# Context rows in contiguous runs per partition, and the first weights issued by ScalarE

## The chip, the cores and the metric

One Trainium2 chip, 8 cores. Each core runs the same program on one element of the batch; nothing is exchanged between cores. The time is device microseconds of the slowest core. Engines are named as in the profile: PE (TensorE), DVE (VectorE), ACT (ScalarE), POOL (GpSimd), SP (SyncE, which here only issues DMAs).

## What is computed

Per batch element, with x of 64 x 256, a context of 1601 x 192, 16 heads of 64, all in float32:

```python
x = x + cross_attention(layernorm(x), context)   # q = x Wq, k = context Wk, v = context Wv, softmax over 1601 keys, Wo, bo
x = x + selective_scan(layernorm(x))             # rmsnorm, 64 states, a scan in chunks of 64 tokens, output projection
x = x + linear(fp6_quantized(x), fp6_quantized(weight)) + bias
```

The softmax is over all keys, and its result is a sum over keys, so the order in which keys are numbered doesn't enter, as long as scores and values use the same one.

## The kernel before

The attention is computed with the key weights folded into the queries: each query, projected by Wq (`project_q`, L1296), is multiplied with Wk (`project_qk`, L1310) and then with the context itself, so that neither keys nor values are made for 1601 rows. The probabilities times the raw context rows give a 192-wide result per query, which goes through Wv and Wo.

The 1601 context rows are cut into 13 tiles of 128 keys (the last holds 65), and these into four groups of 4, 3, 3 and 3 tiles (`GROUPS`, L33). SP loads group g into the tile `raw` (128 partitions x 13 tiles x 192; in the profile `bcr`, whose memory it shares). In `load_rows` (L492) partition p of tile k gets row 128 k + p:

```python
src = ctx_d[k0 * P:(k0 + full) * P, :].rearrange("(k p) d -> p k d", k=full)
sp_.dma_start(raw[:, k0:k0 + full, :], src).then_inc(s_raw[g], 16)
```

so each row of 768 B lies by itself in HBM, as seen from one partition. The last 65 rows come by a DMA of their own (L498). Two engines use `raw`. POOL copies it into `rows` as a high and a low float32r part (L568, L572), for the product with the probabilities. TensorE turns each tile (`turn_columns`, L1270, transposes at L1282 and L1286) into PSUM, from where ACT (L720, L722) and DVE (L965, L971) make the split columns `ct`, for the scores.

The start is written out by hand. SP issues in this order (L490 to L525): x, rows of group 0, first query weights (`wq[:, 0]`, L507), first key weights (`wk[:, 0]`, L508), rows of group 1, second query weights (L510), rows of groups 2 and 3, second key weights (L513), the remaining query and key weights, and then what is needed later. It waits for nothing until L529. `wq_d` and `wk_d` are declared as [4, 128, 2, 256], so one partition's part of one of the four pieces is 2 KB in one run; in the profile their tiles are called `decay`. ACT begins with the load of its function table (L694), then waits for the variance of x from DVE (L697) and runs a logarithm and an exponential (L698, L699) for the layer norm. DVE normalizes x by L946. TensorE runs 22 warm-up passes on an identity (L1268), turns x (L1291), turns group 0, and goes on with

```python
project_q(0)
project_qk(0)
turn_columns(1)
project_q(1)
turn_columns(2)
```

(L1572 to L1576). Then come the tiles of 128 (query, head) pairs, eight in all. For the first, scores of group 0 (L1345 to L1355), the turning of group 3, scores of group 1 and `project_qk(1)` (L1327, its second appearance in the trace), and so on; from the second tile on the transposes of the probabilities (L1366) and the products with `rows` (L1385, L1387) lie between the scores. The scan and the last layer follow, on all engines.

Of the kernel before, what the change touches and what calls it, by code (L numbers as in the profile page):

```python
# [14 lines left out]
P = 128  # L15
# [126 lines left out]
def build_program():  # L142
    nc = bass.Bass("TRN2", target_bir_lowering=False)

    def din(name, shape):
        return nc.dram_tensor(name, shape, F32, kind="ExternalInput").ap()

    x_d = din("x", [NQ, DM])
    ctx_d = din("ctx", [NK, DC])
    din("ctxT", [P + 2 * DT, NK])  # L150
    wq_d, wk_d = din("wq", [QGROUPS, P, 2, 256]), din("wk", [QGROUPS, P, 2, 256])
# [13 lines left out]
    def sem(name):  # L165
        return es.enter_context(nc.semaphore(name))
# [36 lines left out]


    NMAX = max(n for _, n in PARTS)
    rc, yT = sb("rc", [P, 2, NQ]), sb("yT", [P, 2, NQ])
    sq, ve = sb("sq", [P, 2, NMAX]), sb("ve", [P, 2, NMAX])
    rlog, rguess, rnew = (sb(n, [P, 2, NMAX]) for n in ("rlog", "rguess", "rnew"))
    per_part = [(f"_part{p}", n) for p, (_, n) in enumerate(PARTS)]
    rs = [sb("rs" + i, [P, 2, n]) for i, n in per_part]  # L210
    bc = [sb("bc" + i, [P, n]) for i, n in per_part]
# [6 lines left out]
    rms0 = sb("rms_part0", [P, PARTS[0][1]])  # L218

    decay_buf = [sb(f"decay{p}", [P, 2 * STATE * n]) for p, (_, n) in enumerate(PARTS)]  # L220
    state_buf = [sb(f"state{p}", [P, 2 * STATE * n]) for p, (_, n) in enumerate(PARTS)]
    bcr_buf = sb("bcr", [P, 2 * STATE * NMAX])
# [35 lines left out]
    wq = decay_buf[0][:, 0:2048].rearrange("p (j k c) -> p j k c", j=QGROUPS, k=2)  # L258
    wk = decay_buf[1][:, 0:2048].rearrange("p (j m c) -> p j m c", j=QGROUPS, m=2)
# [32 lines left out]
    s_wq = [sem(f"wq_loaded{j}") for j in range(QGROUPS)]  # L292
    s_wk = [sem(f"wk_loaded{j}") for j in range(QGROUPS)]
# [50 lines left out]
    def linker(eng, s):  # L344


        count = [0]

        def mark(ins):
            count[0] += 1  # L350
            ins.then_inc(s, 1)

        def sync():
            eng.wait_ge(s, count[0])

        def sync_but(n):
            eng.wait_ge(s, count[0] - n)

        def link(ins):
            mark(ins)  # L360
            sync()
        return mark, sync, link, sync_but
# [122 lines left out]
    with es, nc.Block() as block:  # L485

        @block.sync
        def _(sp_):

            sp_.dma_start(x0[:], x_d).then_inc(s_x, 16)  # L490

            def load_rows(g):  # L492
                k0, n = GROUPS[g]
                full = n if k0 + n < KT else n - 1
                src = ctx_d[k0 * P:(k0 + full) * P, :].rearrange("(k p) d -> p k d", k=full)
                sp_.dma_start(raw[:, k0:k0 + full, :], src).then_inc(s_raw[g], 16)
                if full < n:
                    sp_.dma_start(raw[0:KLAST, KT - 1, :], ctx_d[(KT - 1) * P:NK, :]).then_inc(s_raw[g], 16)  # L498

            def load_residual():  # L500
                sp_.dma_start(xb[:], x_d).then_inc(s_xb, 16)
                for dst, src in ((bo_r[:], bo_d.partition_broadcast(NQ)), (cols[:], cols_d),
                                 (bias_r[:], fb_d.partition_broadcast(NQ))):
                    sp_.dma_start(dst, src).then_inc(s_vec, 16)

            load_rows(0)
            sp_.dma_start(wq[:, 0], wq_d[0]).then_inc(s_wq[0], 16)  # L507
            sp_.dma_start(wk[:, 0], wk_d[0]).then_inc(s_wk[0], 16)  # L508
            load_rows(1)
            sp_.dma_start(wq[:, 1], wq_d[1]).then_inc(s_wq[1], 16)  # L510
            load_rows(2)
            load_rows(3)
            sp_.dma_start(wk[:, 1], wk_d[1]).then_inc(s_wk[1], 16)  # L513
            for j in range(2, QGROUPS):
                sp_.dma_start(wq[:, j], wq_d[j]).then_inc(s_wq[j], 16)
            for j in range(2, QGROUPS):
                sp_.dma_start(wk[:, j], wk_d[j]).then_inc(s_wk[j], 16)
            load_residual()
            sp_.dma_start(wo[:], wo_d).then_inc(s_wo, 16)
            sp_.dma_start(wv_a[:], wv_d[0:P, :]).then_inc(s_wv, 16)  # L520
            sp_.dma_start(wv_b[:], wv_d[P:DC, :]).then_inc(s_wv, 16)
            for dst, src in ((negA[:], negA_d), (xp_dt, xp_dt_d), (dtwT[:], dtwT_d), (xpT[:, :, 0:STATE], xpT_d[:, :, 0:STATE]),
                             (xpT[:, :, P:STATE + P], xpT_d[:, :, STATE:P]), (opT[:], opT_d)):
                sp_.dma_start(dst, src).then_inc(s_small, 16)
            sp_.dma_start(fw[:], fw_d.rearrange("p h d -> p (h d)")).then_inc(s_fw, 16)  # L525

            for p, (q0, n) in enumerate(PARTS):

                sp_.wait_ge(s_bc, p + 1)  # L529
                mine = bc_scratch[P * q0:P * (q0 + n)]  # L530
                sp_.dma_start(mine.rearrange("(s q) -> s q", q=n)[STATE:P], bc[p][STATE:P, :]).then_inc(s_bcst, 16)
                sp_.wait_ge(s_rowL, NG)
                sp_.wait_ge(s_qp, QGROUPS)
                sp_.wait_ge(s_wdt_mm, 1)
                if p == LAST:
                    sp_.wait_ge(s_scores, NG * TILES)
                sp_.wait_ge(s_bcst, 16 * (p + 1))
                for k in range(BC_LOADS):
                    states = slice(STATE // BC_LOADS * k, STATE // BC_LOADS * (k + 1))
                    src = mine.rearrange("(w s q) -> w s q", w=2, q=n)[1, states]  # L540
                    sp_.dma_start(bcr[p][:, 1, states], src.partition_broadcast(P)).then_inc(s_cr[p][k], 16)
            sp_.wait_ge(s_sum, 1)
            sp_.dma_start(out_d, out_sb[:]).then_inc(s_out, 16)
            sp_.wait_ge(s_out, 16)
# [146 lines left out]
        @block.scalar  # L691
        def _(act):
            mark, sync, link, _ = linker(act, s_ach)
            nc.scalar.preload_act_table_set("natural_log_exp_and_others")  # L694


# [1025 lines left out]
```

## Time and profile before

| what | us |
|---|---|
| median of 3 runs | 153.74 |
| lowest and highest run | 153.37, 155.68 |
| span of the profiled execution, slowest core (core 4) | 153.3 |
| spans of its other cores | 150.7 to 152.0 |

The span runs from the first to the last instruction of a core. The profiled execution has no other time than its span; the lowest run lies 0.1 us above it. Lines such as L1282 are lines of the kernel. `MATMUL` rows on PE are matmuls and transposes alike, `DMA_DIRECT2D` rows on SPq are issues, which end before the data has arrived. A bracket at the end of a row gives the idle time of the engine before it and what ended it. The granted clock is a share of 2.4 GHz; 0.5 is the lower level, 1.2 GHz.

### The profile page before, as it was taken

The page shows a single profiled execution, that of the slowest core. Times are in us where ns is not written, and L with a number is a line of the kernel's source. Part 1 is how long each engine was busy: PE and PEld are TensorE (multiplying, and loading weights), DVE is VectorE, ACT ScalarE, POOL GpSimd, SP SyncE. Part 2 cuts the span into 40 slices and gives each one's busy share as a digit, 9 for nine tenths or more (in the row PEclk, how much of TensorE's full clock was granted, in tenths as well). Part 3 has the DMA queues.
Part 4 walks back from the last instruction along what each step waited for, and adds up shares of the span by engine and source line. Part 5 has one row for each costly group of instructions (what it writes and reads, how often), then busy time and mean ns, then how long its engine had stood idle before and what let it go on. Part 6 is the DMA issues. An engine that isn't in the chain of part 4 may idle for free.

```text
span 153.3 us, 3566 instructions; the slowest of 8 cores (150.7 to 153.3 us)
## 1 busy us (share of the span) xinstructions
PE 139.2 (91%) x995; PEld 124.7 (81%) x995; DVE 98.2 (64%) x230; ACT 70.6 (46%) x192; POOL 62.3 (41%) x91
## 2 busy tenths in 40 slices
PE   5884999999799999999999999999998969989882
PEld 5774898999599999999999998999787948758660
DVE  1344575869945745836847855948957568997661
ACT  3153327555163853354356365669311577930010
POOL 5284830004400020000020739999456799990000
PEclk9999599999999999999999999999999999999997
DMA  2999999300000000000000017000000017000000
GB/s 57 238 269 282 161 285 235 94 0 4 0 0 0 4 2 0 6 0 2 0 4 0 0 27 253 0 0 9 0 0 0 4 14 264 0 0 6 0 0 17
DMA packets 5536, 8.58 MB, mean 56 GB/s; under 512 B 1325, under 2 KB 3406, under 8 KB 5390
## 3 DMA queue, kind: packets, MB, share of 16 engines
q1 hardware_dynamic: 5518, 8.36, 20.6%
q8 instruction: 9, 0.15, 0.4%
q14 instruction: 9, 0.07, 0.2%
HBM read 8.28 MB, written 0.08 MB: 55 GB/s over the span
## 4 chain that ended last, share of the span: by engine, by line
PE 70%; DVE 7%; DMA 6%; issue 5%; POOL 5%; SPq 2%; ACT 2%; DVEq 0%; POOLq 0%; ACTq 0%
PE bank L1385 12%; PE bank L1366 8%; DMA bcr<-ctx 6%; PE bank L1387 6%; PE bank L1539 6%; PE bank L1436 4%; PE bank L1345 4%; PE bank L1348 4%; PE bank L1354 4%; PE bank L1351 4%; PE bank L1355 4%; POOL decay L429 3%; PE bank L1327 2%; PE bank L1419 2%; PE bank L1422 2%
## 5 line engine op out<-in xcount | busy, mean ns | idle before, releaser
L1385 PE MATMUL bank<-rows,ptH 128*128 128x386 f32 (+1 forms) x104 | 34.1, 378 | 0.0
L736 ACT ACTIVATE ptH<-bank 128x384 fp32r<-128x384 f32 (+1 forms) x32 | 16.4, 519 | 24.8 <-PE bank L1366 24.7
L1387 PE MATMUL bank<-rows,ptL 128*128 128x194 f32 (+1 forms) x104 | 26.2, 252 | 0.0
L977 DVE TENSOR_REDUCE cmax<-bank 128x1 f32<-128x384 f32 (+2 forms) x32 | 18.1, 567 | 11.6 <-PE bank L1355 11.5
L988 DVE TENSOR_TENSOR ptL<-bank,ptH 128x384 fp32r<-128x384 f32 (+1 forms) x32 | 18.7, 586 | 9.3 <-ACT ptH L736 9.2
L1097 DVE TENSOR_TENSOR_SCAN state<-decay,bank 128x512 f32<-128x512 f32 x16 | 18.6, 1202 | 3.2 <-PE bank L1517 2.0
L1387 PEld LDWEIGHTS bank<-rows,ptL 128*128 128x128 f32 (+1 forms) x104 | 19.9, 191 | 0.0
L1385 PEld LDWEIGHTS bank<-rows,ptH 128*128 128x128 f32 (+1 forms) x104 | 19.6, 189 | 0.2
L728 ACT ACTIVATE prob<-bank,nmax 128x384 f32<-128x384 f32 (+2 forms) x32 | 17.3, 591 | 2.0 <-DVE nmax L981 1.9
L1366 PE MATMUL bank<-ident,prob 128*128 128x128 f32 (+1 forms) x104 | 16.6, 276 | 0.9 <-DVE ptL L988 0.9
L1539 PE MATMUL bank<-decay,ident 128*128 128x256 f32 x62 | 16.3, 392 | 1.0 <-POOL decay L666 0.7
L1366 PEld LDWEIGHTS bank<-ident,prob 128*128 128x128 f32 (+1 forms) x104 | 12.5, 140 | 3.1 <-issue 1.5
L429 POOL TENSOR_TENSOR decay<-dt_part,negA 128x496 f32<-128x496 f32 x14 | 14.6, 1053 | 0.0
L1539 PEld LDWEIGHTS bank<-decay,ident 128*128 128x128 f32 x62 | 10.8, 190 | 3.4 <-issue 2.4
L1345 PE MATMUL bank<-ct,qpH 128*128 128x384 f32 (+2 forms) x32 | 13.2, 413 | 0.1
L666 POOL TENSOR_TENSOR decay<-state,bcr 128x512 f32<-128x512 f32 x8 | 10.0, 1276 | 5.8 <-DVE state L1097 5.8
L1348 PE MATMUL bank<-ct,qpH 128*128 128x384 f32 (+2 forms) x32 | 11.3, 355 | 0.0
L1354 PE MATMUL bank<-ct,qpH 128*128 128x384 f32 (+2 forms) x32 | 11.3, 352 | 0.0
L1351 PE MATMUL bank<-ct,qpL 128*128 128x384 f32 (+2 forms) x32 | 11.3, 352 | 0.0
L1355 PE MATMUL bank<-ct,qpL 128*128 128x384 f32 (+2 forms) x32 | 11.2, 351 | 0.0
L608 POOL TENSOR_TENSOR xw_part<-rc,cols_s 128x64 f32<-128x64 f32 x1 | 0.6, 605 | 24.4 <-DVE sq L1019 24.4
L594 POOL TENSOR_TENSOR wo_s<-wo_s,wo_mean 128x1024 f32<-128x1024 f32 x2 | 3.8, 1894 | 15.7 <-DVE wo_mean L1215 15.7
(257 smaller groups left out, 276.1 us busy)
## 6 DMA issues: line engine op xcount, KB each, us to landing
decay<-wq SPq DMA_DIRECT2D x4, 256.0 KB, 7.7
decay<-wk SPq DMA_DIRECT2D x4, 256.0 KB, 7.7
wo_s<-wo SPq DMA_DIRECT2D x1, 1024.0 KB, 12.3
bcr<-bc_scratch SPq DMA_DIRECT2D x2, 512.0 KB, 5.0
ct<-bc_scratch SPq DMA_DIRECT2D x2, 512.0 KB, 4.8
bcr<-ctx SPq DMA_DIRECT2D x2, 288.0 KB, 8.1
wv_a<-wv SPq DMA_DIRECT2D x1, 512.0 KB, 10.6
bcr<-ctx SPq DMA_DIRECT2D x1, 384.0 KB, 5.1
```

The costliest lines, as they stand in the source:

```text
L429: return eng.tensor_tensor(dA[p][:, h, s, 1:], dt_[p][:, h, 1:].unsqueeze(1).broadcast_to([P, NS[p], n]), negA[:, h, s].unsqueeze(2).broad ...
L977: ins = dve.tensor_reduce(cmax[:, t % 2, c:c + 1], bank[c][:, 0:n], AX.X, ALU.max)
L988: dve.tensor_tensor(ptL[i % PT_BUFS][:, 0:n, :], pt_of(t, g)[:, 0:n * P].rearrange("p (n q) -> p n q", n=n), ptH[i % PT_BUFS][:, 0:n, :].b ...
L1097: dve.tensor_tensor_scan(out=flat, data0=dA[p][:, h, s, :].rearrange("p s q -> p (s q)"), data1=u_ps[p][i][:], initial=0.0, op0=ALU.mult, ...
L1345: pe.matmul(o, H[0], ctH[:, keys], start=True, stop=False)
L1348: pe.matmul(o, H[0], ctL[:, keys], start=False, stop=False)
L1351: pe.matmul(o, L[0], ctH[:, keys], start=False, stop=False)
L1354: pe.matmul(o, H[1], ctT[:, keys], start=False, stop=False)
L1366: last = pe.transpose(pt_of(t, g)[0:m, k * P:k * P + P], prob[:, (k0 + k) * P:(k0 + k) * P + m], ident[:])
L1385: pe.matmul(o_of(t)[:, 0:RW], ptH[i % PT_BUFS][0:m, k, :], rows[0:m, k0 + k, :], start=k0 + k == 0, stop=False)
L1387: last = pe.matmul(o_of(t)[:, 0:RH], ptL[i % PT_BUFS][0:m, k, :], rows[0:m, k0 + k, 0:RH], start=False, stop=k0 + k == KT - 1)
L1539: last = pe.matmul(red_ps[p][h], ident[:], dA[p][:, h, s0:s0 + per], start=i == half[0] and s0 == s.start, stop=i == half[-1] and s0 + per ...
```

## The change

Row p k + j of a group (k tiles) goes to partition p, tile j, where before row 128 j + p did: each partition reads k neighbouring rows, 3072 B in group 0, 2304 B in groups 1 and 2, and 1536 B in group 3, whose last 65 rows are loaded as before. All that uses `raw` is unchanged, so the keys have another order inside a group, the same in `rows` and in `ct`. The first query and key weights are issued by ACT, ahead of its table load, in place of SP.

```diff
@@ load_rows, SyncE
-                src = ctx_d[k0 * P:(k0 + full) * P, :].rearrange("(k p) d -> p k d", k=full)
+                src = ctx_d[k0 * P:(k0 + full) * P, :].rearrange("(p k) d -> p k d", k=full)
@@ SyncE
             load_rows(0)
-            sp_.dma_start(wq[:, 0], wq_d[0]).then_inc(s_wq[0], 16)
-            sp_.dma_start(wk[:, 0], wk_d[0]).then_inc(s_wk[0], 16)
             load_rows(1)
@@ ScalarE
             mark, sync, link, _ = linker(act, s_ach)
+            act.dma_start(wq[:, 0], wq_d[0]).then_inc(s_wq[0], 16)
+            act.dma_start(wk[:, 0], wk_d[0]).then_inc(s_wk[0], 16)
             nc.scalar.preload_act_table_set("natural_log_exp_and_others")
```

## Rows read from the trace of the kernel before

**Rows 1.** Cores: span and mean granted clock.
```profile
core 4: 153.3 us, clock 0.984
core 5: 152.0 us, clock 0.997
core 6: 151.1 us, clock 0.998
```
**Rows 2.** Page of core 4: 40 slices of the span in tenths, and packets.
```profile
PEclk9999599999999999999999999999999999999997
DMA  2999999300000000000000017000000017000000
...
DMA packets 5536, 8.58 MB, mean 56 GB/s; under 512 B 1325, under 2 KB 3406, under 8 KB 5390
```
**Rows 3.** Chain that ended last, core 4: start us, us, what.
```profile
4.33 9.69 DMA bcr<-ctx
...
14.25 0.52 PE bank L1282 x3
...
19.32 0.89 PE bank L1327 x8
```
**Rows 4.** Windows, core 4: stretch, length, busy us by engine, PEclk, DMA share, GB/s.
```profile
12.10:14.20 2.10, 0.04 (x1) 0.00 (x0) 1.31 (x3) 0.27 (x1) 0.07 (x1) 1.00 0.89 273
14.20:19.30 5.10, 5.05 (x24) 4.47 (x25) 2.09 (x5) 1.73 (x4) 4.42 (x7) 0.67 0.92 192
```
**Rows 5.** Timeline of PE, core 5: start us, us, line, operation, tiles.
```profile
8.00 0.63 PE L1282 MATMUL bank<-ident,bcr 128*128 128x128 f32 x4 [0.66 <-DMA bcr<-ctx]
...
14.44 0.52 PE L1282 MATMUL bank<-ident,bcr 128*128 128x128 f32 x3 [1.09 <-DMA bcr<-ctx]
...
17.79 1.05 PE L1327 MATMUL bank<-bcr,decay 128*128 128x128 f32 x8
```
**Rows 6.** Timeline of PE, core 6.
```profile
7.23 0.66 PE L1282 MATMUL bank<-ident,bcr 128*128 128x128 f32 x4
...
12.55 0.52 PE L1282 MATMUL bank<-ident,bcr 128*128 128x128 f32 x3
...
17.01 1.05 PE L1327 MATMUL bank<-bcr,decay 128*128 128x128 f32 x8
```
**Rows 7.** Windows, core 4: DMA share and GB/s are the last two columns.
```profile
2.40:2.90 0.50, 0.50 (x5) 0.50 (x4) 0.00 (x0) 0.00 (x0) 0.50 (x2) 1.00 0.44 131
2.90:4.30 1.40, 1.40 (x8) 1.40 (x8) 0.74 (x3) 0.00 (x0) 0.43 (x1) 1.00 0.81 179
...
6.00:10.00 4.00, 2.75 (x23) 2.54 (x23) 1.76 (x4) 1.62 (x4) 2.59 (x3) 1.00 1.01 304
...
91.30:94.30 3.00, 3.00 (x22) 2.73 (x21) 1.39 (x3) 1.82 (x4) 2.27 (x4) 1.00 0.98 294
```
**Rows 8.** Timeline of SP's DMA issues, core 4.
```profile
1.69 0.56 SPq L496 DMA_DIRECT2D bcr<-ctx  x1
2.30 0.51 SPq L507 DMA_DIRECT2D decay<-wq  x1
2.85 0.43 SPq L508 DMA_DIRECT2D decay<-wk  x1
3.32 0.43 SPq L496 DMA_DIRECT2D bcr<-ctx  x1
...
4.33 1.69 SPq L496 DMA_DIRECT2D bcr<-ctx  x2
```
**Rows 9.** Timeline of ACT, core 4.
```profile
1.05 1.28 ACT L694 ACT_TABLE_LOAD   x1 [1.05 <-PEq L143]
4.36 0.20 ACT L698 ACTIVATE x0log<-ve 64x1 f32<-64x1 f32 x1 [2.02 <-DVE ve L936]
```
**Rows 10.** Timeline of all engines, core 5.
```profile
5.81 0.40 DVE L946 TENSOR_SCALAR x<-x,mv,x0rs 64x256 f32<-64x256 f32 x1
...
6.87 0.47 PE L1291 MATMUL bank<-ident,x 64*128 64x64 f32 x2
```

## The prediction

> **What bounds the kernel now.** I read the cores first: the time is that of the slowest core, core 4 with 153.3 us; core 5 follows with 152.0 and the others lie lower, core 6 at 151.1 [rows 1]. Core 4 also has the lowest mean clock. So the first question is not what TensorE does for 150 us but what makes one core later than the next. The page's slices of core 4 answer half of it: one slice in forty, the fifth, has a granted clock of about half, and the 16 DMA engines are at nine tenths or more through the slices from 4 to 27 us [rows 2]. The chain of waits shows the other half. Its longest piece by far near the start is the context load that was issued at 4.33 us and landed 9.69 us later; only then do the transposes of the third key group (L1282) begin, at 14.25 us, and from there TensorE hardly pauses until the second query-key product (L1327) at 19.32 us [rows 3]. The windows show why that stretch is long on core 4: from 12.10 to 14.20 us TensorE does next to nothing (0.04 us), and in the 5.10 us behind it the mean granted clock is 0.67, that is, part of it at the lower level, 1.2 GHz [rows 4].
>
> The same steps on core 5 give the price. Its third group starts at 14.44 us after an idle gap of 1.09 us for the context, its second query-key product at 17.79 us: 3.35 us between the two, at full clock [rows 5]. Core 4 took 19.32 - 14.25 = 5.07 us for it. The lost clock costs core 4 1.72 us. What follows is alike: 152.0 - 17.79 = 134.2 us on core 5, 153.3 - 19.32 = 134.0 on core 4, and 151.1 - 17.01 = 134.1 on core 6 [rows 1, 3, 5, 6]. The rest of the kernel is a constant of 134.1 us as far as this change goes, and the end is set by when the context is in SBUF and turned.
>
> There is a floor under that. The first group's transposes on core 6 start at 7.23 us and the third's at 12.55 us with no wait for a load in front of the latter: 5.32 us of TensorE and of the copies that feed it [rows 6]. On core 5 the floor is 8.00 + 5.32 = 13.32 us, and the actual start is 14.44 [rows 5]. So a faster context buys core 5 at most 1.1 us, if its first group doesn't move.
>
> **Longer runs.** The row counts tell what a packet is. Of 5536 packets, 3406 - 1325 = 2081 are between 512 B and 2 KB [rows 2]; the 1601 context rows of 768 B fit there. The query and key weights are declared as [128, 2, 256], contiguous per partition; cut at 256 elements they and two tensors of that form (1280 runs) would put 2560 packets of 1 KB in the same class, which has no room for them. So neighbouring pieces are merged, and the new pattern, of the same form, should give 128 packets per group (3072, 2304, 2304 and 1536 B) plus 65 single rows: 577 for 1601. No instruction is added or removed on any engine: the same slices of the raw tile are turned, split and multiplied, with the keys in another order, the same one for scores and values.
>
> What that is worth: the first three groups are 128 x (4 + 3 + 3) x 768 B = 983 KB. Where the first group's packets run nearly alone, 2.90 to 4.30 us, the rate is 179 GB/s at a share of 0.81, or 221 GB/s for fully busy engines; where 4 KB packets run, 91.3 to 94.3 us, it is 294 at 0.98, or 300 [rows 7]. 983 KB take 4.4 us at the one and 3.3 us at the other: 1.2 us saved (1.17), the upper end. The lower end is nothing: from 6 to 10 us, with rows and 2 KB weight packets mixed, the rate is already 304 GB/s [rows 7], and the third group landed late because of what some engines had queued, not because all were slow. A loss has no row for it. I take 0.4 us, nearer to the mixed row, since most context moves there.
>
> **Weights issued by ScalarE.** On SP the two issues go, 0.51 + 0.43 us and two gaps of 0.04: all later issues come 1.02 us sooner [rows 8]. That alone is worth little: the third and fourth group's issues took 1.69 us for two, against 0.43 for the second group's one [rows 8], so SP was held up by a full queue, and earlier issues join the same queue. On the engines the bytes ahead of the third group are the same. What can be gained is idle time of the engines at the start: shares of 0.44 for 0.5 us and 0.81 for 1.4 us [rows 7] leave 0.28 + 0.27 = 0.55 us, which a second stream may fill. Upper end 0.55, lower end 0; I take 0.2. With the runs that makes 0.6 us earlier landing of the third group (0 to 1.7).
>
> On ScalarE two issues come before the table load. At SP's prices they cost about 1.0 us; at the longest early one here, 1.69/2 = 0.85 each, 1.7. The table load takes 1.28 us from 1.05, so it would end at 3.3 to 4.0 us, and the first use of it (L698) starts at 4.36 after 2.02 us of idling for VectorE [rows 9]. Hidden, with 0.3 us to spare at the worst end; beyond that it costs one for one in the normalization of x. Nothing else is queued on ScalarE there.
>
> The load of x now shares the engines with the first weights. On core 5 VectorE finishes x at 6.21 us and TensorE takes it up only at 6.87, behind its warm-up matmuls [rows 10]; 0.6 us of delay are hidden there, and the first group is later still (8.00).
>
> The cost that isn't hidden is the first group itself. Today its 393 KB go ahead of the weights; then they share with 524 KB that were issued sooner. At 304 GB/s the weights take 1.7 us: the upper end for the delay of the first group, if all of them go first. The lower end is a gain of 0.4 us, the first group's share of the 1.17 us (393 of 983 KB), rounded down. I take a delay of 0.4, as the group's own packets get shorter while they share. Core 5 then turns its first group at 8.4 instead of 8.00 us.
>
> A rule speaks against this part: the Trainium skill, "DMA: Bandwidth & Descriptors", section "Issuing engines are not separate DMA queues", holds that DMAs from several engines run on the same 16 engines and interleave, so that only issue time is saved. By it alone this part's 0.2 us would be 0 and the sum 0.2 us higher. No row here shows a second issuing queue, so the trace neither agrees nor disagrees.
>
> **The sum.** Core 5: third group at the later of 14.44 - 0.6 = 13.84 and 8.4 + 5.32 = 13.72; 13.84. It ends 0.6 us sooner, at 151.4. Core 4: 14.25 - 0.6 = 13.65; its gap shrinks from 2.1 to 1.5 us or less, as its floor moves up too. I take the clock as kept, which lies nearer to core 5's gap than to its own, and it ends at 153.3 - 0.6 - 1.72 = 151.0. Next late is core 5's first group. The page gives a span only; the lowest timed run is 153.37, 0.1 above it, and the median 153.74 is 0.4 above. 151.4 + 0.1 = **151.5 us**, 1.5% under the median; some 2% is about what a measurement of this kernel tells from no change.
>
> **The rivals.**
> *Nothing gained*, 153.5 us: the rate is what all eight cores and their engines get together, short packets or long. For it: 304 GB/s at full share with rows in the mix. Then the third group lands as now and some core again idles 2 us and loses the clock. Against it: 221 GB/s where rows run alone [rows 7]. That the packets stay at 768 B (pieces not merged) ends here too; the counts speak against it. The Trainium skill, same page, section "Specifications", puts the smallest transfer at full rate at 512 B, by which 768 B would already do; the 221 GB/s do not agree with it, the 304 do. Chance 0.17, 0.04 of it for unmerged pieces.
> *All of the upper ends*, 150.6 us: the third group could start 1.7 us sooner, at 12.74, so the floor decides; the first group lands 0.4 sooner, so the third starts at 7.60 + 5.32 = 12.92 on core 5, 1.52 sooner: 152.0 - 1.52 + 0.1. Against it: the weights have to pass somewhere. Chance 0.17.
> *The first group starves*, 154.4 us: the weights go ahead, the first group waits 1.7 us, core 5 turns it at 9.7 and the third at 15.0 instead of 14.44, 0.6 us later; and TensorE, done with x at 7.3 [rows 10], now has a gap of over 2 us before the first group, where the lower clock costs 1.72 us as on core 4: 152.0 + 0.6 + 1.72 + 0.1. It decides from a first group turned after 14.44 - 5.32 = 9.1 us. For it: the weights are issued before the rows. Against: the rows are second on their own queue. Chance 0.08.
>
> **How the numbers follow.** The forecast's case, 150.9 to 152.4, has 0.58. Of the 150.6 case some 0.11 falls below 150.67, the 2% line, and of the forecast's lower tail 0.06: faster 0.17. Above 156.8 lies only a starved first group on several stalls at once: slower 0.03. Within 2%: 0.80. The range of 8 in 10 takes in most of the 150.6 case and the lower part of the nothing-gained one: 150.4 to 153.7.
>
> **What would show it.** Right: 577 context packets; the table load later but L698 still waiting for VectorE; third-group transposes under 14 us on every core; no slice at half clock before 20 us; 134.1 us from L1327 on. Wrong: a gap of 2 us at L1282 with the clock lost, or transposes of the first group later than 9.1 us on some core; L698 waiting for its own engine.

## The result, and the profile after

| kernel | median us | lowest to highest | runs |
|---|---|---|---|
| before | 153.74 | 153.30 to 156.47 | 5 |
| after | 156.69 | 156.54 to 156.97 | 5 |

The ratio is 1.021, with a 95% interval of 1.019 to 1.022: slower, by about 2%, where 151.5 us were forecast. (The ratios leave out runs over 1.5% above the fastest of the same kernel and runs in which one die is slower than the other, so they keep most of after's runs, which are all alike, and drop most of before's runs in which a core lost its clock.) The profiled execution of after took 156.54 us; its slowest core has a span of 155.0 us.

The 3 us between the medians are the distance to before at its best. Two of its five runs here, and 66 of the 95 timed beside the experiments below on five chips, are above 154.5 us; its medians there are 155.1 to 155.7 us, and after's 156.69 is 1.0 to 1.6 above these. In most of its runs some core of before is late, as core 4 is in [rows 1, 3, 4]; in after it is so in every run, and on more cores: 12 of 40 have a span above 153 us, for 100 of 760 in those 95 runs of before.

The cores of after, with span and mean granted clock, answer to [rows 1]:

```profile
core 0: 153.4 us, clock 0.960
core 1: 153.6 us, clock 0.960
...
core 3: 150.4 us, clock 1.000
...
core 6: 150.7 us, clock 0.995
core 7: 155.0 us, clock 0.999
```

Five of the eight cores, at 150.4 to 151.1 us, are ahead of core 5 of before; three are far behind, and the slowest sets the time. In each of the five runs two to four cores lie at 152.2 to 155.4 us, not always the same ones. Core 7's mean clock of 0.999 misleads: the record of its clock begins only at 18.3 us, with a rise, and what lies ahead of it has to be read from the durations.

The page of after (core 7: packets and the second queue) against [rows 2]:

```profile
DMA packets 4512, 8.58 MB, mean 55 GB/s; under 512 B 1325, under 2 KB 1998, under 8 KB 4366
...
q10 hardware_dynamic: 288, 0.52, 1.2%
```

There are 5536 - 4512 = 1024 packets fewer, which is 1601 - 577: neighbouring pieces are merged, as the prediction said. The second queue is ScalarE's.

The chain that ended last on core 7, against [rows 3], now begins with the load of x and not with a load of context:

```profile
1.05 3.33 DMA x<-x
7.91 1.04 PE bank L1282 x4
...
12.08 2.05 PE bank L1327 x8
...
20.99 0.89 PE bank L1327 x8
```

Why x comes first is seen in the timeline of core 7 (queues of ACT and SP, then VectorE and ACT), which answers to [rows 8, 9]:

```profile
1.05 0.39 ACTq L692 DMA_DIRECT2D decay<-wq  x1
1.05 0.58 SPq L490 DMA_DIRECT2D x<-x  x1
1.47 0.45 ACTq L693 DMA_DIRECT2D decay<-wk  x1
...
1.95 1.28 ACT L694 ACT_TABLE_LOAD   x1 [1.95 <-PEq L143]
...
4.49 0.42 DVE L934 BATCH_NORM_STATS2 st<-x 64x6 f32<-64x256 f32 x1 [4.49 <-DMA x<-x]
...
5.54 0.20 ACT L698 ACTIVATE x0log<-ve 64x1 f32<-64x1 f32 x1 [2.31 <-DVE ve L936]
...
6.92 0.40 DVE L946 TENSOR_SCALAR x<-x,mv,x0rs 64x256 f32<-64x256 f32 x1
```

In before the same first step of VectorE, on the same core, reads:

```profile
3.31 0.42 DVE L934 BATCH_NORM_STATS2 st<-x 64x6 f32<-64x256 f32 x1 [3.31 <-DMA x<-x]
```

The weights are issued at the same moment as x. They land at 3.8 to 4.5 us (queries) and 4.9 to 6.5 us (keys), and x, which in before was issued 0.6 us ahead of all other loads, lands up to 1.7 us later: VectorE starts on it at 4.5 us on this core and 4.89 on core 1, instead of 3.3. The rows of the first group are late as well: they land at 7.3 to 8.4 us, where it was 6.1 to 7.9, about when x is normalized. TensorE, done with its warm-up, has nothing to do until then. Its timelines on core 7, on core 1, and on core 3, which has the full clock when it turns x, against [rows 5, 6]:

```profile
1.90 5.04 PE L1268 MATMUL bank<-ident 128*128 128x128 f32 x22 [1.90 <-POOL ident L549]
7.47 0.45 PE L1291 MATMUL bank<-ident,x 64*128 64x64 f32 x2 [0.54 <-DVE x L946]
7.84 1.11 PE L1282 MATMUL bank<-ident,bcr 128*128 128x128 f32 x4
...
12.08 2.05 PE L1327 MATMUL bank<-bcr,decay 128*128 128x128 f32 x8 [0.67 <-DVE bcr L952]
...
16.80 0.85 PE L1282 MATMUL bank<-ident,bcr 128*128 128x128 f32 x3
...
20.83 1.05 PE L1327 MATMUL bank<-bcr,decay 128*128 128x128 f32 x8
```

```profile
7.87 0.30 PE L1291 MATMUL bank<-ident,x 64*128 64x64 f32 x2 [1.85 <-DVE x L946]
8.10 0.97 PE L1282 MATMUL bank<-ident,bcr 128*128 128x128 f32 x4
...
19.41 1.05 PE L1327 MATMUL bank<-bcr,decay 128*128 128x128 f32 x8
```

```profile
7.55 0.30 PE L1291 MATMUL bank<-ident,x 64*128 64x64 f32 x2 [0.61 <-DVE x L946]
7.79 0.66 PE L1282 MATMUL bank<-ident,bcr 128*128 128x128 f32 x4
...
12.86 0.50 PE L1282 MATMUL bank<-ident,bcr 128*128 128x128 f32 x3
...
16.18 1.05 PE L1327 MATMUL bank<-bcr,decay 128*128 128x128 f32 x8
```

All three turn the first group within 0.3 us of each other. What parts them is the clock behind it. The first eight products of L1327 take 2.05 us on core 7, the time at 1.2 GHz, where core 3 takes 1.13. Core 1 lost its clock behind the gap of 1.85 us: it has the upper level from 4.9 to 8.3 us. Core 7 did not have it until 18.3 us. Its 22 warm-up passes took 5.04 us, as they did on cores 2 to 5; but those were raised at 7.1 to 7.6 us, just behind them, while core 7 turned x in 0.45 us and the first group in 1.11, for 0.30 and 0.66 on core 3. The windows of core 0 (1.76 us of gap) show the stretch, granted clock third from the right:

```profile
6.00:8.00 2.00, 0.30 (x3) 0.26 (x4) 0.86 (x4) 0.20 (x1) 0.09 (x1) 1.00 0.99 267
8.00:10.00 2.00, 2.00 (x12) 1.84 (x12) 0.30 (x1) 1.02 (x3) 1.85 (x2) 0.53 0.96 315
...
14.00:16.00 2.00, 2.00 (x16) 1.89 (x15) 1.13 (x2) 1.57 (x3) 2.00 (x4) 0.76 0.93 215
```

At the second L1327 core 1 is 19.41 - 16.18 = 3.2 us behind core 3, and core 7 20.83 - 16.18 = 4.7 us. Behind it nothing differs: 155.0 - 20.83 = 134.2 us on core 7, 150.4 - 16.18 = 134.2 on core 3. No core waits for its third group any more.

### The profile page after: what moved, and what is told of

It is laid out like the page before. It is cut to its first block, busy times and chain, and to the rows that moved or that the text cites. A ratio compares the mean times of both kernels' runs of the same rounds, so it can differ in the third digit from the quotient of the medians.

```text
span 155.0 us, 3566 instructions; the slowest of 8 cores (150.4 to 155.0 us)
## 1 busy us (share of the span) xinstructions
PE 143.1 (92%) x995; PEld 128.5 (83%) x995; DVE 98.2 (63%) x230; ACT 71.0 (46%) x192; POOL 62.2 (40%) x91
## 2 busy tenths in 40 slices
DMA packets 4512, 8.58 MB, mean 55 GB/s; under 512 B 1325, under 2 KB 1998, under 8 KB 4366
## 4 chain that ended last, share of the span: by engine, by line
PE 74%; DVE 8%; issue 6%; POOL 5%; DMA 2%; ACT 2%; DVEq 0%; POOLq 0%; ACTq 0%
PE bank L1385 12%; PE bank L1366 8%; PE bank L1387 6%; PE bank L1539 5%; PE bank L1436 4%; PE bank L1345 4%; PE bank L1348 3%; PE bank L1354 3%; PE bank L1351 3%; PE bank L1355 3%; PE bank L1327 3%; POOL decay L429 3%; DMA x<-x 2%; PE bank L1307 2%; PE bank L1282 2%
## 5 line engine op out<-in xcount | busy, mean ns | idle before, releaser
L1345 PE MATMUL bank<-ct,qpH 128*128 128x384 f32 (+2 forms) x32 | 13.1, 408 | 0.1
L1354 PE MATMUL bank<-ct,qpH 128*128 128x384 f32 (+2 forms) x32 | 11.1, 345 | 0.0
L1348 PE MATMUL bank<-ct,qpH 128*128 128x384 f32 (+2 forms) x32 | 11.0, 345 | 0.0
L1351 PE MATMUL bank<-ct,qpL 128*128 128x384 f32 (+2 forms) x32 | 11.0, 344 | 0.0
L1355 PE MATMUL bank<-ct,qpL 128*128 128x384 f32 (+2 forms) x32 | 11.0, 344 | 0.0
```

The lines of the kernel that those rows point to most:

```text
L1345: pe.matmul(o, H[0], ctH[:, keys], start=True, stop=False)
L1354: pe.matmul(o, H[1], ctT[:, keys], start=False, stop=False)
```

## The experiments

The ratios are to the kernel before, timed on the same chip; its medians there were 155.67 us (first group of experiments, up to the longer warm-up), 155.56 (up to the runs alone again), 155.44 (GpSimd's wait), 155.14 and 155.59, with lowest runs of 152.6 to 153.5.

First the two parts of the change, each alone. The contiguous runs of rows alone, "the runs alone" in what follows (the load's pattern, nothing else):

```diff
-src = ctx_d[k0 * P:(k0 + full) * P, :].rearrange("(k p) d -> p k d", k=full)
+src = ctx_d[k0 * P:(k0 + full) * P, :].rearrange("(p k) d -> p k d", k=full)
```

> Theory X (the first weights, issued by ScalarE together with x, make x land 1 us or more later; TensorE idles behind its warm-up, and on some cores the granted clock falls or does not rise for 7 us or more): with the longer runs alone x lands at 3.2 us again, the first transposes start at 6.3 to 6.9, the third group's at 12 to 13 with little or no wait for the context, no core loses the clock: about 151.5 us, ratio to the kernel before 0.98 to 0.99. Rival R (the runs, or the other order of keys, cost the time): 156 to 157 us, ratio 1.02. Rival Q (a second issuing queue costs time by itself): 153 to 154 us or somewhat less, as the runs are then worth little.

Measured: 152.04 and 152.26 us in two runs, 156.92 and 157.04 in two others. In the profiled one all spans lie between 149.4 and 150.5 us, x lands at 3.2 us, and the third group is turned at 11.7 to 13.0 us. So the longer pieces can bring about 0.9 us (the five runs of before on this chip with no late core took 152.59 to 153.21), but in half of the executions something takes the clock of one to three cores, as in ten of the fifteen of before. That was in no theory.

The weights alone:

```diff
             load_rows(0)
-            sp_.dma_start(wq[:, 0], wq_d[0]).then_inc(s_wq[0], 16)
-            sp_.dma_start(wk[:, 0], wk_d[0]).then_inc(s_wk[0], 16)
...
             mark, sync, link, _ = linker(act, s_ach)
+            act.dma_start(wq[:, 0], wq_d[0]).then_inc(s_wq[0], 16)
+            act.dma_start(wk[:, 0], wk_d[0]).then_inc(s_wk[0], 16)
```

> The weights by ScalarE, rows of 768 B as before. Theory X: x lands past 4 us, in each run some core is at the lower clock between 8 and 18 us: 156 to 157.5 us, ratio 1.02 or more; the other cores are at 151 to 152, since the context still comes in short packets. Rival R: no loss, 153 to 154 us. Rival Q: 156 to 157 us as well.

Measured: 157.54 us (157.00 to 157.65), ratio 1.024, 1.010 to 1.037. x lands at 4.4 to 5.0 us, cores 1, 3 and 5 lose their clock (153.8 to 154.0 us), and core 4, where it is raised only at 18.0 us, ends at 155.5. In the five runs four to seven cores are late. The loss comes with this part.

The changed kernel with ScalarE's issues written behind its table load, to let x go ahead:

```diff
+            nc.scalar.preload_act_table_set("natural_log_exp_and_others")
             act.dma_start(wq[:, 0], wq_d[0]).then_inc(s_wq[0], 16)
             act.dma_start(wk[:, 0], wk_d[0]).then_inc(s_wk[0], 16)
-            nc.scalar.preload_act_table_set("natural_log_exp_and_others")
```

> The whole change, but ScalarE issues the two weights behind its table load, at about 2.3 us in place of 1.05. Theory X: x, issued at 1.06, is read before the weights' packets come (they start over 1 us behind the issue), so it lands at 3.2 to 3.4 us, TensorE has no gap and no core loses the clock: about 151.5 us, ratio 0.98 to 0.99. Rival R and rival Q: 156 to 157 us as the change, since runs and second queue are both there.

Measured: 155.98 us (154.98 to 156.79), ratio 1.014, 1.001 to 1.028. The edit didn't delay the issues at all. The timeline of ACT, core 7:

```profile
1.06 1.28 ACT L692 ACT_TABLE_LOAD   x1 [1.06 <-PEq L143]
1.09 0.38 ACTq L693 DMA_DIRECT2D decay<-wq  x1
1.50 0.45 ACTq L694 DMA_DIRECT2D decay<-wk  x1
```

The load of the table runs while the same engine's queue issues DMAs. x is as late as in the change (4.3 to 5.1 us), so the run tells nothing between the theories. It is in effect a second look at the change: in all four runs some core is late again, though two of the four times are under before's median on this chip.

The changed kernel with a longer warm-up, x as late as before:

```diff
-WARM_UP = 11
+WARM_UP = 14
```

> The whole change, with 14 in place of 11 warm-up matmuls (28 in place of 22 passes, at 0.18 to 0.23 us each 1.1 to 1.4 us more): x lands as late as with the change, but TensorE is busy until 7.0 to 8.3 us. Theory X with the gap as its cause: the clock is kept on nearly all cores, about 152.5 us, ratio 0.985 to 1.0. If x being late costs the time without the clock: 156 to 157 us or more. Rivals R and Q: 156 to 157 us.

Measured: 152.63 us in ten runs, nine of them 152.39 to 153.21 and one, in which all four cores of one die are late, 159.66; ratio 0.998, 0.996 to 1.001. x still lands at 4.4 to 5.5 us and is turned at 7.5 to 8.6, but in the profiled run no core loses its clock there, and all spans are 150.4 to 151.4 us. So the late start costs almost nothing by itself; the clock that it takes along costs the 4 us between 156.69 and 152.63.

Three kernels make x late or early by other means. Before, with x issued behind the first rows (SP's order; no second queue):

```diff
-            sp_.dma_start(x0[:], x_d).then_inc(s_x, 16)
...
             load_rows(0)
+            sp_.dma_start(x0[:], x_d).then_inc(s_x, 16)
```

> The kernel before with one thing changed: SP issues x behind the first group's rows. No second queue, rows of 768 B, weights by SP. Theory X: x lands at 5.2 to 6.8 us, TensorE idles 1 to 3 us behind its warm-up, and cores lose the clock or don't get it: 156 us or more. If x being late matters without the clock: the first transposes at 8.6 to 10 us, the third group's 5.3 us later at 14 to 15: 154 to 155 us. Rival Q (the second queue is the cause): about 153.5, as before.

Measured: 157.83 us (157.47 to 158.32), ratio 1.026, 1.013 to 1.040. Here x is turned at 8.98 us on core 0, after a gap of 2.64 us, and all cores end at 154.6 to 156.8 us. The rows are early here (4.2 to 5.3 us) and x is later than in the change (5.0 to 6.5), so a late x alone is enough to cost the clock; no second queue, and no late rows, are needed for it.

The changed kernel with the weights held back until x has landed:

```diff
+            nc.scalar.preload_act_table_set("natural_log_exp_and_others")
+            act.wait_ge(s_x, 16)
             act.dma_start(wq[:, 0], wq_d[0]).then_inc(s_wq[0], 16)
             act.dma_start(wk[:, 0], wk_d[0]).then_inc(s_wk[0], 16)
-            nc.scalar.preload_act_table_set("natural_log_exp_and_others")
```

> The whole change, but ScalarE waits until x has landed before it issues the two weights, at about 3.3 us. Runs and second queue are both there. Theory X: x lands at 3.2, x is turned at 6.3 to 6.9, no gap, no core loses the clock; the weights land at 6 to 7.5 us, in time: 151.5 to 152.3 us, ratio 0.98 to 0.995. Rival Q: 156 us, ratio 1.02.

Measured: 158.43 us (157.84 to 159.62), ratio 1.032, 1.022 to 1.041; a miss. x and the first group are early again on seven cores (core 3 shows what is described below for the runs alone), but the wait comes back in another place. The timeline of PE, core 0 (L1307 is L1306 of before):

```profile
6.58 0.66 PE L1283 MATMUL bank<-ident,bcr 128*128 128x128 f32 x4
...
12.44 0.66 PE L1307 MATMUL bank<-xT,decay 128*128 128x64 f32 x2 [4.77 <-DMA decay<-wq]
```

Issued at 3.33 us, the query weights land at 12.30 us, behind all that SP had issued by then (its last, a group of rows issued at 3.25, landed at 10.67); TensorE idles 4.77 us for them and loses the clock there.

The changed kernel with x ahead of the weights on ScalarE's own queue, SP beginning with the rows:

```diff
-            sp_.dma_start(x0[:], x_d).then_inc(s_x, 16)
...
             mark, sync, link, _ = linker(act, s_ach)
+            act.dma_start(x0[:], x_d).then_inc(s_x, 16)
             act.dma_start(wq[:, 0], wq_d[0]).then_inc(s_wq[0], 16)
```

> The whole change, but ScalarE issues x too, ahead of the two weights, and SP begins with the rows. On its queue x is now in front of the weights and shares the engines with the first rows only. Theory X: x lands at 3.2 to 3.8 us, x is turned at 6.4 to 7.1, the clock is kept: 151.8 to 152.8 us. If any sharing of the engines by two queues at the start delays x: past 4 us, and 156 us as the change.

Measured: 158.90 us (158.53 to 159.21), ratio 1.034, 1.023 to 1.044. Now the rows, at 4.0 to 5.3 us, land ahead of x, which comes at 4.7 to 5.9; on core 7 TensorE waits 2.43 us for x. Of two loads issued at once on two queues the small one is not served first.

In this kernel VectorE's last steps on x were longer as well on most cores (up to 1.25 us for L945, before's L946), which led back to the open question of the first experiment. The runs alone, run again on another chip:

> The runs alone once more, with more rounds, as only two of its four times were undisturbed the first time (152.04 and 152.26 us). Theory X: x at 3.2 us, no core at the lower clock between 7 and 20 us, 151.8 to 152.5 us, ratio 0.98 to 0.995. If the runs are worth nothing: ratio 1.0.

Measured: 156.23 us (155.54 to 156.99), ratio 1.017, 1.007 to 1.026. In each of the six runs exactly one core, another one each time, lies at 154.0 to 155.4 us, and the others at 149.4 to 150.9. In the profiled run it is core 5, and its timeline of VectorE, GpSimd and TensorE shows why:

```profile
5.26 0.15 DVE L942 TENSOR_TENSOR x0rs<-x0rs,x0guess 64x1 f32<-64x1 f32 x1
5.50 0.82 POOL L568 CAST rows<-bcr 128x768 fp32r<-128x768 f32 x1 [2.17 <-DMA bcr<-ctx]
5.51 0.82 DVE L943 SCALAR_TENSOR_TENSOR x0rs<-x0rs,x0guess 64x1 f32<-64x1 f32 x1
...
6.44 1.86 DVE L946 TENSOR_SCALAR x<-x,mv,x0rs 64x256 f32<-64x256 f32 x1
6.47 1.67 POOL L572 TENSOR_TENSOR rows<-bcr,rows 128x768 fp32r<-128x768 f32 x1
...
8.44 0.31 PE L1291 MATMUL bank<-ident,x 64*128 64x64 f32 x2 [1.50 <-DVE x L946]
```

The rows landed so early here, at 5.4 us, that GpSimd splits them while VectorE still normalizes x. L943 lasts exactly as long as GpSimd's cast, 0.82 us instead of 0.15, and L946 ends 0.16 us behind GpSimd's subtraction, 1.86 us instead of 0.40. The Trainium skill, "SBUF — State Buffer", section "SBUF: two separate sides", says that some VectorE operations (those with two inputs in SBUF, or in a two-port mode) share a pair of ports with GpSimd: whichever starts first holds it for a whole instruction, and the other blocks. The trace agrees as to the two durations; as to who is first, L946 is recorded 0.03 us ahead of the subtraction, and it is VectorE that waits. In the profile of before GpSimd's first cast begins at 6.22 us or later on every core, behind L946. So I tried the runs alone with GpSimd told to wait for x:

```diff
                 pool.wait_ge(s_raw[g], 16 * (1 + (full < n)))
+                pool.wait_ge(s_x0, 1)
```

> The long runs alone, with GpSimd made to wait for x normalized (L946) before it splits each group of context rows. Theory C (collision): in the second look at the runs alone, on core 5 the first rows landed at 5.4 us, GpSimd's cast (5.50 to 6.32) and subtraction (6.47 to 8.14) ran beside VectorE's last steps on x, and these took 0.82 instead of 0.15 us and 1.86 instead of 0.40 us; TensorE waited 1.50 us for x and lost its clock. With the wait L943 takes 0.15 and L946 0.40 us on every core, x is turned at 6.3 to 6.9 us, no core loses its clock, every span is 149.4 to 150.9 us, and the time is 151.0 to 152.5 us in every run, 0.985 to 0.995 of the kernel before. Rival S (the cores that lose their clock do so for a reason of their own, not for the collision): one core in most runs stays at 154.0 to 155.4 us and the time at 155 to 157 us.

Measured: 152.66 us (152.54 to 153.10), ratio 0.985, 0.979 to 0.991. No core loses its clock, every span is 150.1 to 151.5 us in all five runs, and the last step on x (L947 here, L946 before) takes 0.40 or 0.41 us on every core. On core 0 the rows were there first, and GpSimd's cast waits for x:

```profile
5.83 0.40 DVE L947 TENSOR_SCALAR x<-x,mv,x0rs 64x256 f32<-64x256 f32 x1
...
6.36 0.83 POOL L569 CAST rows<-bcr 128x768 fp32r<-128x768 f32 x1 [3.02 <-DVE x L947]
...
6.69 0.33 PE L1292 MATMUL bank<-ident,x 64*128 64x64 f32 x2
```

The collision is seen in one profiled run; that it is what the runs alone suffered from follows from the wait: no late core in five runs, where eight of ten had one without it. The ratio flatters, as most of before's runs that it counts here are at 155 us; the gain over the runs alone is from 156.23 us, on another chip, to 152.66. The same wait in the kernel before:

> The kernel before with the same wait of GpSimd for x normalized. In the profile of before the first rows landed behind L946 on every core (GpSimd's cast begins at 6.22 to 7.98 us, L946 ends at 6.15 to 6.2), so a collision there is a matter of when the first rows come in. Theory C: its usual time of 153 to 154 us stays, and its longer runs of 155 us and more, where they have one core that lost its clock, go; its lead over the kernel before lies between 0 and 1 per cent. By theory S the long runs stay. Against the long runs with the same wait (run beside it) it is slower by 0.5 to 1.5 us, as its third group of rows lands 1 to 2 us later; if the long runs are worth nothing, the two agree within 0.3 us.

Measured: 155.79 us (153.97 to 159.21), ratio 1.001, 0.995 to 1.007. Its runs of 155 us and more stayed, as the rival said; the wait cures the runs alone and not the kernel before. In the profiled run core 0 is the late one, with its clock low until 14.9 us (L1328 2.05 us), though x was there when its warm-up ended and it waited only 0.49 us for the first rows.

The runs alone with 14 warm-up products and GpSimd left free:

> The long runs alone with 14 warm-up products instead of 11 and GpSimd left free to split its rows at once. Warm-up then ends at 7.0 us (clock high) to 8.1 us (clock low), so on most cores x is no longer what TensorE waits for, and where GpSimd's work stretches VectorE's last steps on x (x done at 8.3 us on the core seen) the gap is 0.2 to 1.3 us instead of 1.5. If it is the gap ahead of the turn of x that costs the clock, as with 14 warm-up products in the changed kernel (152.63 us), the time is 152.3 to 153.5 us in nearly all runs, with at most one run in five above 154.5 us; the stretched steps of VectorE stay in the trace. If stretched VectorE steps cost by themselves, whatever TensorE does meanwhile, one core stays at 154.0 to 155.4 us and the time at 155 to 157 us.

Measured: 152.75 us (152.16 to 152.87, twelve runs), ratio 0.993, 0.989 to 0.997. On core 5 the collision is there in full, and TensorE waits for x:

```profile
6.29 1.85 DVE L946 TENSOR_SCALAR x<-x,mv,x0rs 64x256 f32<-64x256 f32 x1
6.32 1.67 POOL L572 TENSOR_TENSOR rows<-bcr,rows 128x768 fp32r<-128x768 f32 x1
...
8.29 0.30 PE L1291 MATMUL bank<-ident,x 64*128 64x64 f32 x2 [1.46 <-DVE x L946]
8.52 0.66 PE L1282 MATMUL bank<-ident,bcr 128*128 128x128 f32 x4
```

It keeps its clock and ends at 151.1 us. Nearly the same gap, 1.50 us behind 11 warm-up products, cost core 5 its clock in the second run of the runs alone. That pair alone says little, since core 6 of the change kept its clock across 1.46 us behind 11; but gaps of 1.76 and 1.85 us cost cores 0 and 1 of the change their clock behind 11 products, and one of 1.91 us did not behind 14 (the change with 14, core 1). So the length of the gap alone doesn't decide, and the longer warm-up covers gaps of this length.

Both covers together:

> The long runs, GpSimd waiting for x normalized, and 14 warm-up products: both covers at once. If 152.5 us is what a kernel with no lost clock has left (slowest span 150.4 to 151.1 us and 1.5 us outside it), both together give what each gives: 152.3 to 153.1 us, within 0.3 per cent of the long runs with GpSimd's wait alone (152.66 us) and of the changed kernel with 14 warm-up products (152.63 us). If the longer warm-up delays the turn of x where it used to be waiting for nothing, it is 0.3 to 1 us slower than with 11.

Measured: 152.71 us (152.49 to 152.81, twelve runs), ratio 0.996, 0.995 to 0.998: neither adds to the other.

Three kernels with 14 warm-up products, on one chip: before, the change, and the runs alone.

> The kernel before with 14 warm-up products instead of 11 and nothing else. If the long runs of the kernel before come from a clock that its short warm-up doesn't hold or raise in time (core 0 beside GpSimd's wait: 2.05 us for the 8 products of L1327, no gap above 0.67 us ahead of it), they go, and the time is 153.0 to 154.0 us in nearly all runs: what is left to the long runs of context is then 0.3 to 1.3 us, as the third group still lands at 12.3 to 14.2 us. If they come from the wait for the third group (1 to 2 us idle), which a longer warm-up doesn't touch, runs of 155 us and more stay.

> The changed kernel with 14 warm-up products, beside the long runs alone with 14. By the prediction's terms (a second stream saves 0.2 us of idle DMA time) it is 0.2 us faster than these; if x, which lands 1 to 2 us later, decides when TensorE starts on cores whose warm-up ends early, it is 0.2 to 0.6 us slower; if the low-clock cores, whose longer warm-up ends at 8 us, are the last in both, the two agree within 0.2 us. I take the last, 152.6 us for both.

> The long runs alone with 14 warm-up products, beside the two others: 152.4 to 152.9 us, as measured before on another chip; 0.3 to 1.3 us under the kernel before with 14 warm-up products if the runs are worth what the earlier landing of the third group says, the same if nothing.

| with 14 warm-up products | median us | lowest to highest, 12 runs each | ratio to before with 11, 95% |
|---|---|---|---|
| before | 153.45 | 153.12 to 155.55 | 0.998 (0.992 to 1.003) |
| the change | 152.73 | 152.40 to 153.37 | 0.997 (0.996 to 0.999) |
| the runs alone | 152.74 | 152.05 to 152.86 | 0.995 (0.991 to 0.999) |

The largest step is before's own: 155.59 us with 11 products on this chip (29 runs, 21 above 154.5), 153.45 with 14. The ratio of 0.998 hides it, since it leaves most of those 21 out. The weights on ScalarE's queue are worth nothing once the clock is covered, and cost it where it is not. The runs are worth 0.7 us, and more than that in the worst case: of the twelve runs of before with a long warm-up three are at 155.0 to 155.6 us, and in the profiled one (core 7, timeline of PE) it is the 1.75 us of waiting for the third group behind which the clock goes, as in [rows 3, 4]:

```profile
14.43 0.52 PE L1282 MATMUL bank<-ident,bcr 128*128 128x128 f32 x3 [1.75 <-DMA bcr<-ctx]
...
16.97 0.74 PE L1282 MATMUL bank<-ident,bcr 128*128 128x128 f32 x3
...
19.34 1.05 PE L1327 MATMUL bank<-bcr,decay 128*128 128x128 f32 x8
```

With the longer pieces, and 14 products or GpSimd's wait, one of 63 runs (that of 159.66 us) is above 153.4.

## Why the prediction was wrong

**The step that failed** is the one on the load of x: that it "now shares the engines with the first weights" was seen, and then closed with "0.6 us of delay are hidden there". The delay itself was never worked out; it got the room that it would fit in, and no term in the sum. x is a load of 66 KB beside 524 KB issued in the same moment, and it landed 1.0 to 1.7 us later. By the prediction's own number, 1.7 us for the weights at 304 GB/s, the upper end stood on the page, but it was put on the first rows and not on x. With it L946 ends at 7.1 to 7.8 us instead of 6.2 [rows 10], and TensorE, warm-up done, waits 0.4 to 1.9 us. That a late x is enough is shown by x behind the rows; that the clock is what makes the wait dear is shown by 14 warm-up products with x just as late.

**The first rows** were the term beside it, a delay of 0.4 us. They landed 0.7 us later than in before in the mean of the cores (7.7 for 7.0), and 1.5 later than in the runs alone (6.2), where no weights go ahead: near the term's upper end. With x on time TensorE would have waited for them until about 7.4 to 7.8 us on the three late cores. How much of the gap is x's and how much the rows' no run separates; the weights ahead of both are the common cause.

**The price of the clock** was mis-sized too, and the forecast itself took it as kept: 1.72 us in the sums for core 4 and for the starved group, from core 4 of before, whose clock came back inside the stretch. Lost at 8 us instead, it stays low until 15 us on cores 0 and 1 and until 18.3 on core 7, and costs 3.1 to 3.2 and 4.7 us against core 3.

**Outside the span** lie 1.5 us and not 0.1: 156.54 - 155.0 here, 152.04 - 150.5 in the runs alone. The prediction set the profiled span of before beside the lowest of other runs, when that execution was itself one with a lost clock. The 152.0 us of core 5 were the base that fits the median (152.0 + 1.5 = 153.5). That the median of three was so low was luck, as the later runs of before show.

**The runs** were right in kind: 577 packets, the third group sooner. Their size was low. The third group lands at 11.3 to 12.8 us with the runs alone, where it was 12.3 to 14.2: 1.3 us sooner in the mean, just past the term's upper end of 1.2, and not the 0.4 taken. With the weights on a queue of their own it is 10.7 to 11.8, 2.2 sooner in all, where 0.6 (0 to 1.7) was forecast. The wait for it was gone on all cores of after, so that the floor decided, and by then the floor began late.

**Held:** 134.2 us behind the second L1327, for 134.1; 5.07 us from first to third group on core 3, for 5.32; ScalarE's issues hidden, with L698 still waiting 2.31 us for VectorE; the first group of cores with their clock at 7.8 to 8.5 us, for 8.4. On two of these five x set that start, on the other three the rows, by 0.2 to 0.4 us, as on core 5:

```profile
7.96 0.31 PE L1291 MATMUL bank<-ident,x 64*128 64x64 f32 x2 [1.02 <-DVE x L946]
8.50 0.63 PE L1282 MATMUL bank<-ident,bcr 128*128 128x128 f32 x4 [0.23 <-DMA bcr<-ctx]
```

**The second stream**, 0.2 us, is nothing in the time (152.73 against 152.74). The rule that the prediction weighed against it (the Trainium skill, "DMA: Bandwidth & Descriptors", section "Issuing engines are not separate DMA queues") gave nothing for it, and the runs agree, with these two times. Its other half, that DMAs of several engines interleave, is what x met: 4.2 to 4.9 us instead of 3.2.

**The rivals.** *The first group starves* had the right mechanism, weights ahead, a gap, the clock, and a chance of 0.08; but it watched L1282 for a first group after 9.1 us, and the gap opened one step earlier, at L1291, with x and the rows late together. No term of the prediction asked when x would land, and none of its signs of being wrong appeared: the first group's turn began at 8.5 us at the latest. Two of its signs of being right failed instead, on three cores: the clock, and a third group under 14 us (15.9 to 16.8). *Nothing gained* is refuted by the third group's landing. *All of the upper ends* is reached by no run, the lowest of all being 152.04 us; but its floor did decide, and that run's slowest span, 150.5 us, is the one it implies (152.0 - 1.52), so its time fails by what lies outside the span.

**What stays open** is which core loses its clock, or gets it late, in a given run. Of after's cores, core 6 kept it across a gap of 1.46 us, and core 7 went without it after one of 0.54, where core 5 was raised behind one of 1.02. That the late rise belongs to the change is seen only in how often it comes: a span above 154.5 us with a mean clock of 0.99 or more stands for 5 of 40 cores of after, 16 of 760 of before, and none of 384 in the four sets of twelve with the longer pieces and 14 products. The long runs of before are only partly explained: a longer warm-up takes most of them away, the wait for the third group is behind the one seen, and why core 0 beside GpSimd's wait stayed at the low level until 15 us isn't known.

## What to carry to other kernels

When a transfer moves to another queue, work out the new landing time of every load in flight beside it, the small critical one first, and follow it to the first engine that idles; "there is some slack" is no term of a sum. An earlier landing can also start work on an engine that collides with the critical one: look at what it triggers, on GpSimd beside VectorE above all. And before tuning transfers by tenths, make sure that no core can lose its clock: here three more warm-up products turned the change's 156.7 us into 152.7 and before's 155.6 into 153.5, which no order of the loads tried did in every run.

## What the runs showed of the hardware that was not expected

- ScalarE's queue issues DMAs while its own table load runs: load from 1.06 to 2.34 us, first issue at 1.09.
- Of loads issued at once on two queues, the small one (66 KB) landed at 4.2 to 4.9 us, among 524 KB, instead of 3.2. Issued 2.3 us later, behind what SP had issued, the 524 KB landed at 10.6 to 13.8 us.
- A step of VectorE on 64 x 1 elements took 0.82 us instead of 0.15, and one on 64 x 256 took 1.86 instead of 0.40, beside GpSimd's work on other tiles.
- 1.5 to 1.6 us of the time lie outside the longest span, in every execution on record with both (156.54 and 155.0, 152.04 and 150.5, 152.79 and 151.2).
